# MLP stage of a windowed transformer block: second norm's scale folded into VectorE's product, its shift carried by x1, output lag ten to twelve

## Chip, cores and metric

The kernel runs on one core of a Trainium2 chip. The metric is the device time of one execution in microseconds (us). Times of instructions come from the hardware profiler's record of one execution.

## What is computed

The input x has the shape 8 x 128 x 128 x 32 in float32: 131,072 positions of 32 channels. One block of a windowed transformer is applied to it. Cut to what matters here:

```python
a = shifted_window_attention(x, ...)              # 4 x 4 windows, 4 heads
x = x + layernorm(a, norm1_g, norm1_b)            # this sum is x1
h = gelu(x @ fc1_w.T + fc1_b) @ fc2_w.T + fc2_b   # 32 -> 128 -> 32 channels
x = x + layernorm(h, norm2_g, norm2_b)
```

where layernorm(v, g, b) = (v - mean) / sqrt(var + 1e-5) * g + b over the 32 channels. The output has the shape of x.

## The kernel before, in words

The work is cut into 64 steps of 2,048 positions (`STEPS`). A step is a tile of 128 partitions (4 groups of 32 channels) by 512 columns (`COLS`). After a setup of some 27 us, in which weights are put into block form by small matmuls and VectorE copies, come two stages: the attention over all 64 steps, whose result x1 goes to DRAM (`x1_scratch`), then the MLP over all 64 steps. Each engine runs its own queue, written out in full: `mlp_loads` (SyncE, line 574), `mlp_pe` (TensorE, 601), `mlp_act` (ScalarE, 634), `mlp_dve` (VectorE, 660) and `mlp_pool` (GpSimd, 682) each say what one engine does in iteration t, and `schedule` (219) calls them for t = 0, 1, 2 and so on. The order within an engine is the order of these lines; engines meet only through semaphores, on which `wait` (210) waits. Below, "step s" is the data and "iteration t" the place in the queues.

In iteration t of the MLP stage

- SyncE loads x1 of step t + 4 from DRAM (`MLP_LEAD`, line 584), sends a finished group of roots to DRAM (594), and stores the output of step t - 11 (598);
- TensorE makes the hidden layer of step t in two pairs of matmuls (612), the second matmul of step t - 1 into `f_bank` (620, eight pieces in the profile), and adds the squares of step t - 2 into the variance bank by four small matmuls (629);
- ScalarE takes the two Gelus of step t (641) and the square of f of step t - 1 (646). After the last step of a group of six (`GROUP`) it loads the table for logarithms (653), takes the logarithm of the variances of the group (655) and the exponential (658), which gives 1/sqrt(var); the next Gelu loads its own table again;
- VectorE copies f of step t - 1 out of PSUM, with the centred bias of fc2 added (664), multiplies f of step t - 10 by the broadcast roots (670), and turns the output of step t - 11 into row order by four transposes (677);
- GpSimd broadcasts the roots of step t - 8 from DRAM over the channels (a DMA, `ROOT_LAG`, 690), and for step t - 10 (`MLP_LAG`) scales and shifts the product by the norm's g and b (697) and adds x1 (701).

Mean and centring need no instruction in the stage: the weights of fc2 are centred in the setup. The roots go by way of DRAM because a row per group of channels has to be spread over 32 partitions. The buffers: `m_x` and `m_f` hold 18 steps, `m_r` (broadcast roots) 3, `m_t` (product) and `m_y` (sum) 2, `root` and its copy in DRAM 3 groups. The broadcast for step s waits until the product of step s - 3 is done (its buffer), and stands in GpSimd's queue behind the addition of step s - 3. In the profile most of these buffers have the name `placed`, since they lie in a tensor of the attention stage; `x_scratch` is x1 in DRAM and `fc_b` a bias of the MLP.

```python
# mlp_dve, line 667 on
wait(eng, f"r_in{w}", ...)                    # broadcast of this step has landed
wait(eng, "mz_done", t - MLP_LAG - 1)
nc.vector.tensor_tensor(m_t[...], m_f[...], m_r[:, w, :], ALU.mult)
# mlp_pool, line 693 on
nc.gpsimd.tensor_scalar(m_z, m_t[:, u, :], chan[:, G2:G2 + 1], chan[:, B2:B2 + 1], ALU.mult, ALU.add)
nc.gpsimd.tensor_tensor(m_y[:, u, :], m_z, m_x[...], ALU.add)
```

Of the kernel before, what the change touches and what calls it, by code (L numbers as in the profile page):

```python
# [23 lines left out]
ALU = mybir.AluOpType  # L24
# [17 lines left out]
MLP_UNROLL = 18  # L42
GROUP = 6
MLP_LAG = 10
MLP_LEAD = 4
ROOT_LAG = 8
# [65 lines left out]
def window_block(nc, inputs, packed, place, out):  # L112
    ctx = ExitStack()
    with ctx:
# [24 lines left out]
        proj_b, fc2_b = sb("proj_b", [128, 1]), sb("fc2_b", [128, 1])  # L139
        ls_in, ls = sb("ls_in", [HEADS, 1]), sb("ls", [128, 1])  # L140
# [35 lines left out]
        def mlp_buf(n):  # L176
# [6 lines left out]
        m_x, m_f = sb("m_x", [128, MLP_UNROLL, COLS]), mlp_buf(MLP_UNROLL)  # L183
        hid = mlp_buf(2 * GROUPS)
        m_sq, m_r, m_t = mlp_buf(2), mlp_buf(3), mlp_buf(2)
        m_z = mlp_buf(1)[:, 0, :]
# [15 lines left out]
            m_in0 m_in1 m_in2 m_in3 m_in4 m_in5 sp_passed h_ready gelu_done f_ready f_copied msq_ready fold_done log_done root_ready  # L202
            root_out0 root_out1 root_out2 r_in0 r_in1 r_in2 pool_passed mt_done mz_done my_done y_ready y_out0 y_out1""".split()
# [307 lines left out]
        def attn_pool(eng, k, v):  # L511
# [52 lines left out]
        def group_of(k, v, lag):  # L564

            return MLP_UNROLL // GROUP * k + (v - lag) // GROUP

        def roots_due(t, v):

            if isinstance(t, int) and t >= STEPS:  # L570
                return t == STEPS + 1
            return v % GROUP == 1 and on(t, 2)

        def mlp_loads(eng, k, v):
            t = MLP_UNROLL * k + v
            if on(t, -MLP_LEAD):
                if isinstance(t, int) and t == -MLP_LEAD:
# [3 lines left out]
                wait(eng, "my_done", t + MLP_LEAD + 1 - MLP_UNROLL)  # L581
                eng.sem_inc(S["sp_passed"], 1)
                wait(eng, "h_ready", 2 * (t + MLP_LEAD + 1 - 6))
                eng.dma_start(m_x[:, (v + MLP_LEAD) % MLP_UNROLL, :],
                              x1_dram[bass.ds(t + MLP_LEAD, 1)].rearrange("o p n -> (o p) n")
                              ).then_inc(S[f"m_in{(v + MLP_LEAD) % 6}"], 16)
            if roots_due(t, v):
                m = group_of(k, v, 2)
                q = (v - 2) // GROUP % 3
                wait(eng, "root_ready", m + 1)  # L590
                if isinstance(t, int):

                    wait(eng, "mt_done", GROUP * (m - 1))
                eng.dma_start(root_dram[q].rearrange("x (j n) -> j x n", n=128), root[:, q, :]).then_inc(S[f"root_out{q}"], 16)
            if on(t, MLP_LAG + 1):
                u = (v - MLP_LAG - 1) % 2
                wait(eng, "y_ready", t - MLP_LAG)
                eng.dma_start(y_steps[bass.ds(t - MLP_LAG - 1, 1)].rearrange("o p f -> (o p) f"), Y[:, u, :]
                              ).then_inc(S[f"y_out{u}"], 16)

        def mlp_pe(eng, k, v):
            t = MLP_UNROLL * k + v
            if on(t, 0):
                wait(eng, f"m_in{v % 6}", 16 * (3 * k + v // 6 + 1))
                for p in range(2):
                    if isinstance(t, int) and t == 0 and p == 1:
# [4 lines left out]
                    for g in (2 * p, 2 * p + 1):  # L611
                        mm = nc.tensor.matmul(h_pair(2 * v + p)[:, g % 2, :], w1[32 * g:32 * g + 32, :],  # L612
                                              m_x[32 * g:32 * g + 32, v % MLP_UNROLL, :], start=True, stop=True)
                    mm.then_inc(S["h_ready"], 1)
            if on(t, 1):

                wait(eng, "gelu_done", 2 * t)
                wait(eng, "f_copied", t - 1)
                for g in range(GROUPS):
                    mm = nc.tensor.matmul(f_bank[32 * g:32 * g + 32, :], w2[:, :], hid[:, 4 * ((v - 1) % 2) + g, :],  # L620
                                          start=True, stop=True, skip_group_check=True)
                mm.then_inc(S["f_ready"], 1)
            if on(t, 2):

                n = (v - 2) % GROUP
                wait(eng, "msq_ready", t - 1)
                wait(eng, "log_done", group_of(k, v, 2))
                for j in range(4):
                    mm = nc.tensor.matmul(var_bank[32 * j:32 * j + 32, :], cst["c_fold"][:, 32 * n:32 * n + 32],
                                          m_sq[:, v % 2, j * 128:(j + 1) * 128], start=(n == 0), stop=True,  # L630
# [3 lines left out]
        def mlp_act(eng, k, v):  # L634
            t = MLP_UNROLL * k + v
            if on(t, 0):
                for p in range(2):
                    wait(eng, "h_ready", 2 * t + p + 1)
                    wait(eng, "f_ready", t - 1)
                    first = 4 * (v % 2) + 2 * p  # L640
                    nc.scalar.activation(hid[:, first:first + 2, :], h_pair(2 * v + p), ACT.Gelu, bias=fc1_b[:, 0:1]  # L641
                                         ).then_inc(S["gelu_done"], 1)
            if on(t, 1):
                wait(eng, "f_copied", t)
                wait(eng, "fold_done", t - 2)
                nc.scalar.activation(m_sq[:, (v - 1) % 2, :], m_f[:, (v - 1) % MLP_UNROLL, :], ACT.Square
                                     ).then_inc(S["msq_ready"], 1)
            if roots_due(t, v):

                m = group_of(k, v, 2)  # L650
                q = (v - 2) // GROUP % 3
                last = isinstance(t, int) and t >= STEPS
                nc.scalar.preload_act_table_set("natural_log_exp_and_others")
                wait(eng, "fold_done", STEPS if last else GROUP * (m + 1))
                nc.scalar.activation(log_var[:, :], var_bank, ACT.Ln, bias=ln_eps[:, 0:1]).then_inc(S["log_done"], 1)
                wait(eng, "log_done", m + 1)
                wait(eng, f"root_out{q}", 16 * (k + (v - 2) // MLP_UNROLL))
                nc.scalar.activation(root[:, q, :], log_var[:, :], ACT.Exp, scale=-0.5).then_inc(S["root_ready"], 1)

        def mlp_dve(eng, k, v):  # L660
            t = MLP_UNROLL * k + v
            if on(t, 1):
                wait(eng, "f_ready", t)
                nc.vector.tensor_scalar(m_f[:, (v - 1) % MLP_UNROLL, :], f_bank, fc2_b[:, 0:1], None, ALU.add  # L664
                                        ).then_inc(S["f_copied"], 1)
            if on(t, MLP_LAG):
                w = (v - MLP_LAG) % 3
                wait(eng, f"r_in{w}", 16 * (MLP_UNROLL // 3 * k + (v - MLP_LAG) // 3 + 1))
                wait(eng, "mz_done", t - MLP_LAG - 1)
                nc.vector.tensor_tensor(m_t[:, (v - MLP_LAG) % 2, :], m_f[:, (v - MLP_LAG) % MLP_UNROLL, :], m_r[:, w, :],  # L670
                                        ALU.mult).then_inc(S["mt_done"], 1)
            if on(t, MLP_LAG + 1):
                u = (v - MLP_LAG - 1) % 2
                wait(eng, "my_done", t - MLP_LAG)
                wait(eng, f"y_out{u}", 16 * pair(k, v, MLP_LAG + 1, MLP_UNROLL))
# [198 lines left out]
```

## Time and profile before

| what | us |
|---|---|
| median of three timed runs | 1093.18 (1084.83 to 1096.35) |
| the profiled execution | 1088.28 |
| its span | 1086.4 |
| TensorE busy | 959.6 (88%) |
| VectorE busy | 894.3 (82%) |
| GpSimd busy | 838.6 (77%) |
| ScalarE busy | 723.7 (67%) |
| attention stage, about | 27 to 812 |
| MLP stage, about | 812 to 1086 |

The shares are means over stages with different limits. In rows of a timeline the columns are start, duration, engine, line, operation, out<-in, count and, in brackets, idle time of the engine just before with what ended it. PE is TensorE, DVE VectorE, ACT ScalarE, POOL GpSimd and SPq the queue of SyncE.

### The profile page before, as it was taken

Reading aid. Unit: us, or ns where it says so; the run is one execution under the profiler, and the core shown is the slowest. Engines: PE = TensorE matmul, PEld = TensorE weight load, DVE = VectorE, ACT = ScalarE, POOL = GpSimd, SP = SyncE. Lnnn points to the kernel's source line nnn. Section 1 sums busy time; section 2 is a strip of 40 time slices with the busy share of each in tenths; the row PEclk is TensorE's granted clock in tenths of the full one; section 3 lists DMA queues with packets and bytes.
Section 4 is the critical chain, followed back from the end, with each engine's and each line's share of the span. In section 5 each row is a group of like instructions: output and inputs, shape, how many; then the busy total and the mean of one; then the engine's idle time right before and its main releaser. Section 6 shows DMA issues by size and latency. Waiting matters only on the chain.

```text
span 1086.4 us, 30059 instructions
## 1 busy us (share of the span) xinstructions
PE 959.6 (88%) x11162; PEld 495.4 (46%) x11162; DVE 894.3 (82%) x1897; ACT 723.7 (67%) x1073; POOL 838.6 (77%) x1097
## 2 busy tenths in 40 slices
PE   2899999999999999999999999999848889887860
PEld 1455555555555555555555555555523222222210
DVE  1699999999999999999999999999851577776766
ACT  0566666666766666666666666666537989888860
POOL 4588888888888888888888888888830477677777
PEclk9999999999999999999999999999987988889875
DMA  5222222222222222222222222222113567777654
GB/s 46 51 48 80 61 66 68 75 63 64 82 61 63 71 74 62 65 82 61 65 66 78 62 66 74 68 64 73 42 40 117 167 204 220 217 224 219 201 171 155
DMA packets 80532, 104.19 MB, mean 96 GB/s; under 512 B 33764, under 2 KB 35204, under 8 KB 80388
## 3 DMA queue, kind: packets, MB, share of 16 engines
q1 hardware_dynamic: 62420, 85.37, 27.7%
q0 software_dynamic: 17584, 16.90, 5.5%
q8 instruction: 90, 1.47, 0.6%
q14 instruction: 54, 0.44, 0.1%
q10 hardware_dynamic: 384, 0.00, 0.0%
HBM read 51.04 MB, written 34.28 MB: 79 GB/s over the span
## 4 chain that ended last, share of the span: by engine, by line
PE 49%; DVE 12%; issue 12%; ACT 11%; DMA 8%; POOL 6%; SPq 1%; POOLq 0%; DVEq 0%; ACTq 0%
PE bank L274 14%; DMA placed<-root_scratch 8%; PE bank L339 6%; PE bank L331 6%; PE bank L294 6%; PE bank L317 5%; PE bank L324 5%; DVE PT L407 4%; ACT r_a L394 4%; DVE smax L456 4%; ACT r_a L396 4%; POOL m_y L701 3%; PE bank L612 2%; POOL placed L697 2%; PE bank L620 1%
## 5 line engine op out<-in xcount | busy, mean ns | idle before, releaser
L541 POOL TENSOR_SCALAR placed<-kn,const_sb 128x512 f32<-128x512 f32 x512 | 343.0, 692 | 7.9 <-DVE kn L498 7.9
L274 PE MATMUL bank<-placed,PT 128*32 128x144 f32 x4096 | 152.6, 289 | 22.1 <-DVE PT L407 6.0
L519 POOL TENSOR_TENSOR o_sum<-OT 128x256 f32<-128x256 f32 x128 | 94.0, 734 | 99.9 <-DVE OT L439 99.9
L274 PEld LDWEIGHTS bank<-placed,PT 128*32 128x32 f32 x4096 | 116.4, 110 | 86.3 <-issue 59.8
L641 ACT ACTIVATE placed<-bank,fc_b 128x1024 f32<-128x1024 f32 x128 | 135.4, 1114 | 13.3 <-PE bank L612 13.0
L294 PEld LDWEIGHTS bank<-placed,qm 128*32 128x32 f32 x4096 | 104.0, 109 | 80.1 <-issue 80.1
L294 PE MATMUL bank<-placed,qm 128*32 128x128 f32 x4096 | 138.4, 276 | 0.0
L612 PE MATMUL bank<-m_x,w 32*128 32x512 f32 x512 | 111.7, 732 | 17.8 <-DMA m_x<-x_scratch 9.3
L530 POOL TENSOR_SCALAR qm<-qn,rows_scale 128x512 f32<-128x512 f32 x128 | 88.2, 701 | 26.6 <-DVE qn L486 23.1
L664 DVE TENSOR_SCALAR placed<-bank,fc_b 128x512 f32<-128x512 f32 x64 | 46.5, 727 | 65.8 <-PE bank L620 65.8
L428 DVE TENSOR_TENSOR On<-bank,rdenm 128x256 f32<-128x256 f32 x256 | 94.4, 408 | 2.3
L439 DVE STREAM_TRANSPOSE OT<-On 128x512 f32<-128x512 f32 x128 | 91.1, 711 | 4.4
L385 ACT ACTIVATE r_k<-bank,norm_bias 128x512 f32<-128x512 f32 x64 | 44.0, 688 | 74.7 <-PE bank L331 74.7
L462 DVE TENSOR_TENSOR P<-bank,smax 128x512 f32<-128x512 f32 x128 | 88.5, 691 | 4.4
L620 PE MATMUL bank<-placed,w 128*32 128x512 f32 x512 | 77.9, 683 | 12.8 <-DVE placed L664 12.6
L373 ACT ACTIVATE r_q<-bank,norm_bias 128x512 f32<-128x512 f32 x64 | 44.0, 688 | 67.7 <-PE bank L317 67.6
L690 POOL DMA_DIRECT2D placed<-root_scratch x64 | 44.9, 701 | 57.2 <-DMA root_scratch<-root 57.2
L407 DVE STREAM_TRANSPOSE PT<-P 128x512 f32<-128x512 f32 x128 | 87.9, 687 | 0.7 <-ACT P L350 0.5
L456 DVE TENSOR_REDUCE smax<-bank 128x32 f32<-128x512 f32 x128 | 87.0, 680 | 0.0
L701 POOL TENSOR_TENSOR m_y<-placed,m_x 128x512 f32<-128x512 f32 x64 | 81.7, 1277 | 5.7
L554 POOL TENSOR_TENSOR x<-ln_z,xT 128x512 f32<-128x512 f32 x64 | 81.5, 1273 | 5.3
L350 ACT ACTIVATE P<-P 128x512 f32<-128x512 f32 x128 | 79.2, 619 | 7.4 <-DVE P L462 7.4
(106 smaller groups left out, 1890.3 us busy)
## 6 DMA issues: line engine op xcount, KB each, us to landing
X<-x SPq DMA_DIRECT2D x64, 256.0 KB, 2.8
placed<-v_sb SPq DMA_DIRECT2D x512, 32.0 KB, 2.0
x_scratch<-x SPq DMA_DIRECT2D x64, 256.0 KB, 2.2
m_x<-x_scratch SPq DMA_DIRECT2D x64, 256.0 KB, 4.4
placed<-root_scratch POOLq DMA_DIRECT2D x64, 256.0 KB, 6.1
y<-Y SPq DMA_DIRECT2D x64, 256.0 KB, 4.3
root_scratch<-root SPq DMA_DIRECT2D x11, 64.0 KB
const_sb<-constants SPq DMA_DIRECT2D x1, 639.5 KB
```

The lines of the kernel that those rows point to most:

```text
L274: mm = nc.tensor.matmul(bank[32 * g:32 * g + 32, 6 + n // 2, (n % 2) * VW:(n % 2 + 1) * VW], PT[:, st * 128 + g * 32:st * 128 + g * 32 + 3 ...
L294: mm = nc.tensor.matmul(s_ps[half][32 * jw:32 * jw + 32, cols(n)], qm[:, u, w, :, :].rearrange("p b n -> p (b n)"), kblk[:, u, w, :], star ...
L407: nc.vector.transpose(PT[:, cols], P[:, cols]).then_inc(S["pt_ready"], 1)
L428: last = nc.vector.tensor_tensor(On[:, half, n * 256:(n + 1) * 256].rearrange("p (n h d) -> p n h d", n=2, d=HD), bank[:, 6 + n, 0:2 * VW] ...
L439: nc.vector.transpose(OT[:, half, :], On[:, half, :]).then_inc(S["ot_ready"], 1)
L456: nc.vector.tensor_reduce(smax[:, half, :], s_ps[half].rearrange("p (c m) -> p c m", m=N), AX_X, ALU.max).then_inc(S["max_done"], 1)
L519: nc.gpsimd.tensor_tensor(o_sum[:, half * 256:(half + 1) * 256].rearrange("p (w n) -> p w n", n=N), o[:, 0], o[:, 1], ALU.add).then_inc(S[ ...
L541: last = nc.gpsimd.tensor_scalar(kblk[:, v % 2, :, j * N:(j + 1) * N], kn[:, v % 2, :].rearrange("p (w m) -> p w m", m=N), cst["c_mask_row ...
L612: mm = nc.tensor.matmul(h_pair(2 * v + p)[:, g % 2, :], w1[32 * g:32 * g + 32, :], m_x[32 * g:32 * g + 32, v % MLP_UNROLL, :], start=True, ...
L620: mm = nc.tensor.matmul(f_bank[32 * g:32 * g + 32, :], w2[:, :], hid[:, 4 * ((v - 1) % 2) + g, :], start=True, stop=True, skip_group_check ...
L641: nc.scalar.activation(hid[:, first:first + 2, :], h_pair(2 * v + p), ACT.Gelu, bias=fc1_b[:, 0:1]).then_inc(S["gelu_done"], 1)
L701: nc.gpsimd.tensor_tensor(m_y[:, u, :], m_z, m_x[:, (v - MLP_LAG) % MLP_UNROLL, :], ALU.add).then_inc(S["my_done"], 1)
```

## The change

Five things are done.

1. GpSimd's scaling (697) and its buffer `m_z` go. VectorE's product becomes one instruction that multiplies f by the scale g of the norm and by the roots, and GpSimd only adds x1.
2. The shift b of the second norm is carried by x1: the first norm's shift in the attention stage becomes `x1_shift`, the sum of both shifts. As x1 also feeds the MLP, the bias of fc1 is lowered by fc1_w times b in the setup (one more matmul, two small VectorE instructions, one wait of VectorE on itself).
3. `MLP_LAG` goes from 10 to 12 and `ROOT_LAG` from 8 to 10.
4. The root's write to DRAM waits for products of one group less: `GROUP * (m - 2)` in place of `GROUP * (m - 1)`.
5. The queues are written with one counter t; the increments of `sp_passed` and of GpSimd's `carrier` go in the MLP stage. The rings keep their 18 steps.

```diff
-MLP_UNROLL = 18
+F_RING, X_RING = 18, 18
-MLP_LAG = 10
+MLP_LAG = 12
-ROOT_LAG = 8
+ROOT_LAG = 10
...
-                nc.gpsimd.tensor_scalar(ln_z[:, :], ln_t[:, :], chan[:, G1:G1 + 1], chan[:, B1:B1 + 1],
+                nc.gpsimd.tensor_scalar(ln_z[:, :], ln_t[:, :], chan[:, G1:G1 + 1], x1_shift[:, 0:1],
                                         ALU.mult, ALU.add).then_inc(S["z_done"], 1)
...
+        def group_due(t):
+            s = t - 2
+            return s // GROUP if 0 <= s < STEPS and (s % GROUP == GROUP - 1 or s == STEPS - 1) else None
...
+        def mlp_loads(eng, t):
+            s = t + MLP_LEAD
...
+                wait(eng, "my_done", s + 1 - X_RING)
+                wait(eng, "h_ready", 2 * (s - 5))
...
+            m = group_due(t)
+            if m is not None:
                 wait(eng, "root_ready", m + 1)
-                    wait(eng, "mt_done", GROUP * (m - 1))
+                wait(eng, "mt_done", GROUP * (m - 2))
...
+        def mlp_dve(eng, t):
...
+            s = t - MLP_LAG
+            if 0 <= s < STEPS:
+                wait(eng, f"r_in{s % 3}", 16 * (s // 3 + 1))
+                wait(eng, "my_done", s - 1)
+                nc.vector.scalar_tensor_tensor(m_t[:, s % 2, :], m_f[:, s % F_RING, :], chan[:, G2:G2 + 1],
+                                               m_r[:, s % 3, :], ALU.mult, ALU.mult).then_inc(S["mt_done"], 1)
...
+        def mlp_pool(eng, t):
+            s = t - ROOT_LAG
+            if 0 <= s < STEPS:
+                m, n = s // GROUP, s % GROUP
+                wait(eng, f"root_out{m % 3}", 16 * (m // 3 + 1))
+                wait(eng, "mt_done", s - 2)
+                eng.dma_start(m_r[:, s % 3, :],
+                              root_dram[m % 3, GROUPS * n:GROUPS * n + GROUPS, :].unsqueeze(1).broadcast_to([GROUPS, C, COLS])
+                              ).then_inc(S[f"r_in{s % 3}"], 16)
+            s = t - MLP_LAG
+            if 0 <= s < STEPS:
+                wait(eng, "mt_done", s + 1)
+                wait(eng, "y_ready", s - 1)
+                nc.gpsimd.tensor_tensor(m_y[:, s % 2, :], m_t[:, s % 2, :], m_x[:, s % X_RING, :], ALU.add
                                         ).then_inc(S["my_done"], 1)
...
+            nc.tensor.matmul(bank[:, 1, 2:3], w_src[:, 3 * C:3 * C + HIDDEN], chan_in[:, B2:B2 + 1], **one)
...
-            nc.vector.tensor_copy(chan[:, :], bank[:, 0, 0:8])
+            nc.vector.tensor_copy(chan[:, :], bank[:, 0, 0:8]).then_inc(S["cols_ready"], 1)
+            dve.wait_ge(S["cols_ready"], 1)
...
+            nc.vector.tensor_tensor(x1_shift[:, :], bank[:, 0, B1:B1 + 1], chan[:, B2:B2 + 1], ALU.add)
+            nc.vector.tensor_tensor(fc1_b[:, :], fc1_b[:, :], bank[:, 1, 2:3], ALU.subtract)
```

## Rows read from the trace of the kernel before

**Rows 1.** TensorE's granted clock in 40 slices of the span, in tenths.

```profile
PEclk9999999999999999999999999999987988889875
```

**Rows 2.** Busy time by stretch; the first column is start:end, last DMA share, GB/s.

```profile
core 0: us, PE busy (x) PEld busy (x) DVE busy (x) ACT busy (x) POOL busy (x), PEclk, DMA share, GB/s
829.38:841.89 12.51, 12.51 (x124) 4.84 (x120) 3.75 (x5) 12.51 (x16) 0.00 (x0) 1.00 0.23 65
...
862.36:1040.76 178.40, 148.89 (x1160) 48.16 (x1152) 129.50 (x289) 152.03 (x177) 129.29 (x145) 0.88 0.73 216
...
1055.50:1086.40 30.90, 0.00 (x0) 0.00 (x0) 19.00 (x48) 0.00 (x0) 23.60 (x26) 0.50 0.48 161
```

**Rows 3.** ScalarE's timeline: a pause for roots, the next pause, the last root.

```profile
842.14 1.28 ACT L653 ACT_TABLE_LOAD   x1
...
845.46 2.12 ACT L641 ACTIVATE placed<-bank,fc_b 128x1024 f32<-128x1024 f32 x2
...
851.19 0.63 ACT L646 ACTIVATE placed<-placed 128x512 f32<-128x512 f32 x1 [1.09 <-DVE placed L664]
...
862.36 1.28 ACT L653 ACT_TABLE_LOAD   x1
...
1055.15 0.31 ACT L658 ACTIVATE root<-log_var 128x128 f32<-128x128 f32 x1
```

**Rows 4.** Waits from 862.36 to 1040.76: total us, times, longest.

```profile
DVE placed L670 <- DMA placed<-root_scratch: 22.6, 22, 2.2
ACT placed L646 <- DVE placed L664: 21.5, 24, 2.0
POOL placed L690 <- DMA root_scratch<-root: 21.3, 8, 3.6
```

**Rows 5.** Timeline of all engines in the group after 973 us.

```profile
975.45 0.53 SPq L594 DMA_DIRECT2D root_scratch<-root  x1
...
979.73 0.70 POOL L690 DMA_DIRECT2D placed<-root_scratch  x1 [3.24 <-DMA root_scratch<-root]
...
982.96 1.24 DVE L677 STREAM_TRANSPOSE Y<-m_y 128x128 f32<-128x128 f32 x4 [1.17 <-POOL m_y L701]
...
992.34 0.69 DVE L670 TENSOR_TENSOR placed<-placed 128x512 f32<-128x512 f32 x1 [0.69 <-DMA placed<-root_scratch]
```

**Rows 6.** GpSimd's timeline, one scaling and one addition.

```profile
965.37 0.77 POOL L697 TENSOR_SCALAR placed<-placed,chan 128x512 f32<-128x512 f32 x1 [0.94 <-DVE placed L670]
966.23 1.27 POOL L701 TENSOR_TENSOR m_y<-placed,m_x 128x512 f32<-128x512 f32 x1
```

**Rows 7.** VectorE's timeline beside it: one step and the start of the next.

```profile
963.77 0.75 DVE L664 TENSOR_SCALAR placed<-bank,fc_b 128x512 f32<-128x512 f32 x1 [1.23 <-PE bank L620]
964.44 0.68 DVE L670 TENSOR_TENSOR placed<-placed 128x512 f32<-128x512 f32 x1
...
966.20 0.72 DVE L664 TENSOR_SCALAR placed<-bank,fc_b 128x512 f32<-128x512 f32 x1
966.82 1.22 DVE L670 TENSOR_TENSOR placed<-placed 128x512 f32<-128x512 f32 x1
```

**Rows 8.** Line 690, the 64 broadcasts: from issue to landing.

```profile
DMA to landing us min/median/max: 5.1/6.1/7.9
```

**Rows 9.** Group of line 505 over the span: count, busy us, mean ns, idle before.

```profile
L505 DVE SCALAR_TENSOR_TENSOR ln_t<-bank,proj_b,r_a 128x512 f32<-128x512 f32 x64 | 48.0, 751 | 16.9 <-ACT r_a L396 16.9
```

**Rows 10.** TensorE's timeline before and after a pause for roots.

```profile
951.03 1.07 PE L620 MATMUL bank<-placed,w 128*32 128x512 f32 x8 [1.45 <-DVE placed L664]
...
958.06 1.94 PE L620 MATMUL bank<-placed,w 128*32 128x512 f32 x8
...
960.35 2.09 PE L612 MATMUL bank<-m_x,w 32*128 32x512 f32 x8
```

**Rows 11.** VectorE's timeline after the last activation: first and last of eight products.

```profile
1058.29 1.40 DVE L670 TENSOR_TENSOR placed<-placed 128x512 f32<-128x512 f32 x1 [0.70 <-DMA placed<-root_scratch]
...
1079.30 1.05 DVE L670 TENSOR_TENSOR placed<-placed 128x512 f32<-128x512 f32 x1 [0.71 <-DMA placed<-root_scratch]
```

**Rows 12.** TensorE's timeline in the setup, a matmul with one column.

```profile
22.20 0.57 PE L763 MATMUL bank<-chan,const_sb 128*128 128x1 f32 x2
```

More of the change, by code:

```diff
@@ L139, in window_block @@
         proj_b, fc2_b = sb("proj_b", [128, 1]), sb("fc2_b", [128, 1])
+        x1_shift = sb("x1_shift", [128, 1])
         ls_in, ls = sb("ls_in", [HEADS, 1]), sb("ls", [128, 1])
@@ L639, in mlp_act @@
                     wait(eng, "f_ready", t - 1)
-                    first = 4 * (v % 2) + 2 * p
-                    nc.scalar.activation(hid[:, first:first + 2, :], h_pair(2 * v + p), ACT.Gelu, bias=fc1_b[:, 0:1]
+                    first = 4 * (t % 2) + 2 * p
+                    nc.scalar.activation(hid[:, first:first + 2, :], h_pair(2 * t + p), ACT.Gelu, bias=fc1_b[:, 0:1]
                                          ).then_inc(S["gelu_done"], 1)
[L643 to L652, printed above, removed]
+            s = t - 1
+            if 0 <= s < STEPS:
+                wait(eng, "f_copied", s + 1)
+                wait(eng, "fold_done", s - 1)
+                nc.scalar.activation(m_sq[:, s % 2, :], m_f[:, s % F_RING, :], ACT.Square).then_inc(S["msq_ready"], 1)
+            m = group_due(t)
+            if m is not None:
@@ L653, in mlp_act @@
                 nc.scalar.preload_act_table_set("natural_log_exp_and_others")
-                wait(eng, "fold_done", STEPS if last else GROUP * (m + 1))
+                wait(eng, "fold_done", min(GROUP * (m + 1), STEPS))
                 nc.scalar.activation(log_var[:, :], var_bank, ACT.Ln, bias=ln_eps[:, 0:1]).then_inc(S["log_done"], 1)
                 wait(eng, "log_done", m + 1)
-                wait(eng, f"root_out{q}", 16 * (k + (v - 2) // MLP_UNROLL))
-                nc.scalar.activation(root[:, q, :], log_var[:, :], ACT.Exp, scale=-0.5).then_inc(S["root_ready"], 1)
@@ L660, in mlp_dve @@
[L660 to L664, printed above, removed]
-                                        ).then_inc(S["f_copied"], 1)
[L666 to L675, printed above, removed]
+                wait(eng, f"root_out{m % 3}", 16 * (m // 3))
@@ new lines, in mlp_act @@
+                nc.scalar.activation(root[:, m % 3, :], log_var[:, :], ACT.Exp, scale=-0.5).then_inc(S["root_ready"], 1)
+        def mlp_dve(eng, t):
+            s = t - 1
+            if 0 <= s < STEPS:
+                wait(eng, "f_ready", s + 1)
+                nc.vector.tensor_scalar(m_f[:, s % F_RING, :], f_bank, fc2_b[:, 0:1], None, ALU.add
+                                        ).then_inc(S["f_copied"], 1)
+            s = t - MLP_LAG
+            if 0 <= s < STEPS:
+                wait(eng, f"r_in{s % 3}", 16 * (s // 3 + 1))
+                wait(eng, "my_done", s - 1)
+                nc.vector.scalar_tensor_tensor(m_t[:, s % 2, :], m_f[:, s % F_RING, :], chan[:, G2:G2 + 1],
+                                               m_r[:, s % 3, :], ALU.mult, ALU.mult).then_inc(S["mt_done"], 1)
+            s = t - MLP_LAG - 1
+            if 0 <= s < STEPS:
+                wait(eng, "my_done", s + 1)
+                wait(eng, f"y_out{s % 2}", 16 * (s // 2))
@@ L736, in _ @@
             schedule(sp, lambda k, v: attn_loads(sp, k, v), ATTN_UNROLL, 4)
-            for first in range(-MLP_LEAD, 0):
-                mlp_loads(sp, -1, MLP_UNROLL + first)
-            schedule(sp, lambda k, v: mlp_loads(sp, k, v), MLP_UNROLL, MLP_LAG + 2)
+            for t in range(-MLP_LEAD, STEPS + MLP_LAG + 1):
+                mlp_loads(sp, t)
             for u in range(2):
@@ L771, in _ @@
             schedule(pe, lambda k, v: attn_pe(pe, k, v), ATTN_UNROLL, 3)
-            schedule(pe, lambda k, v: mlp_pe(pe, k, v), MLP_UNROLL, 2)
+            for t in range(STEPS + 2):
+                mlp_pe(pe, t)
         @block.scalar
@@ L786, in _ @@
             schedule(act, lambda k, v: attn_act(act, k, v), ATTN_UNROLL, 3)
-            schedule(act, lambda k, v: mlp_act(act, k, v), MLP_UNROLL, 2)
+            for t in range(STEPS + 2):
+                mlp_act(act, t)
         @block.vector
@@ L849, in _ @@
             schedule(dve, lambda k, v: attn_dve(dve, k, v), ATTN_UNROLL, 4)
-            schedule(dve, lambda k, v: mlp_dve(dve, k, v), MLP_UNROLL, MLP_LAG + 2)
+            for t in range(STEPS + MLP_LAG + 1):
+                mlp_dve(dve, t)
         @block.gpsimd
@@ L856, in _ @@
             schedule(pool, lambda k, v: attn_pool(pool, k, v), ATTN_UNROLL, 3)
-            schedule(pool, lambda k, v: mlp_pool(pool, k, v), MLP_UNROLL, MLP_LAG + 2)
+            for t in range(STEPS + MLP_LAG):
+                mlp_pool(pool, t)
 def kernel(**inputs):
```

109 lines of the change are left out of this document (36 added, 73 removed).

## The prediction

> **What bounds the kernel now.** I read the profile in this order. First the slices of the span: TensorE's granted clock is full for about three quarters of it, through the attention stage, and starts to fall and rise where the MLP stage begins [rows 1]. The change touches the attention stage only in one scalar address, so everything is decided in the MLP stage. Next the table by stretches [rows 2]: five steps before the first roots (12.51 us, 2.50 a step) show ScalarE busy the whole time; in the eight full groups of six steps between 862.36 and 1040.76 it is busy 152.03 of 178.40; and after the last activation 30.90 us remain in which only outputs are finished. So the stage's floor is ScalarE's, and something keeps it from that floor.
>
> ScalarE's own timeline gives the floor [rows 3]. A group of six steps costs six times 2.50 plus the pause for the roots: two table loads, a logarithm and an exponential, from 842.14 to the next Gelu at 845.46, 3.32 us. That is 15.0 + 3.3, say 18.4 us. The measured group is 178.40/8 = 22.3 us, 3.9 above the floor.
>
> The waits of the same stretch say who takes the 3.9 [rows 4]. ScalarE's square waits 21.5 us for VectorE's copy of f, 2.7 a group. VectorE for its part waits 22.6 us for the broadcasts of the roots, and GpSimd 21.3 us, 2.7 at each of the eight groups, for the roots to come to DRAM. One group shows how these hang together [rows 5]: SyncE sends the roots at 975.45; GpSimd, which is at the broadcast for a step only eight behind, stands until 979.73, and behind it in its queue stand the scaling and the addition of steps whose products are long there; VectorE's transposes then lack m_y (1.17 us before 982.96), the copy of f behind them is late, and the ring of three broadcast buffers runs behind for the rest of the group (0.69 us of waiting again at 992.34). In other groups TensorE's clock takes its part as well (below).
>
> **The change part by part.** The path of one output step is: broadcast lands, VectorE product, GpSimd scaling, GpSimd addition; and the broadcast three steps on is issued right behind the addition. VectorE's transposes follow beside it.
>
> GpSimd's scaling goes, 64 instructions of 0.77 us [rows 6]. GpSimd is not the bound, so its busy time is not the gain; the gain is on this loop. Now product, hand-over (965.12 to 965.37, [rows 6, 7]), scaling, hand-over and addition take 0.70 + 0.25 + 0.77 + 0.09 + 1.27 = 3.1 us, and the broadcast lands 6.1 us after its issue (5.1 to 7.9, [rows 8]): 9.2 us for three steps, 3.05 a step. Afterwards 0.70 + 0.25 + 1.27 + 6.1 = 8.3 us, 2.8 a step or 16.6 a group, under the floor.
>
> The product becomes one VectorE instruction with a scalar and two tensors. No row shows it with both tensors in SBUF; the nearest are today's product, 0.68 us when nothing is in its way [rows 7], and the same kind of instruction in the attention stage with one tensor in PSUM, 751 ns [rows 9]. I take 0.70, the row of the same operands; between the ends lie 0.07 a step, 0.4 a group. VectorE's step (copy, product, four transposes) is 2.43 us, from 963.77 to 966.20 [rows 7], just under ScalarE's 2.50.
>
> The same rows show a collision: the product that begins at 966.82, while the addition of 966.23 (1.27 us) runs, takes 1.22 instead of 0.68, ending 0.54 behind the addition. Now this recurs in a lockstep: 0.25 + 0.77 + 0.09 + 1.27 + 0.54 = 2.9 us a step, since the scaling pushes the addition onto the next product. Without it the addition runs from 0.25 to 1.52 us after the product's end, beside the transposes and the copy, which fill VectorE from 965.12 to 966.82, 1.70 us; the next product starts behind it. The Trainium skill, SBUF — State Buffer, section "SBUF: two separate sides", states that a VectorE instruction with two SBUF inputs and a GpSimd one that reads SBUF exclude each other for a whole instruction. By that rule the new instruction collides just as the old one did, whenever it meets an addition; if it met one at each step, the sum would be the third rival's.
>
> The output lag goes from ten to twelve and the broadcast from eight to ten steps behind; the distance of two between them stays. The roots are in DRAM 4.3 us after SyncE sends them [rows 5], which is 3.3 - 1.3 = 2.0 us after the pause begins, so 6.3 after it. GpSimd's first broadcast of that group now comes two steps, 5 us, later in its queue, some 9 us after the pause begins. So the wait of 2.7 goes, and nothing queues behind it any more. What is late next is the ring: 8.3 us against three ScalarE steps of 7.5, 0.8 over, once a group, because the pause gives the ring 3.3 back. Of the 0.8 some 0.3 is hidden, since the square comes behind two Gelus (2.12) while second matmul (1.07) and copy (0.72) need 1.8 [rows 3, 7, 10]. I take 0.5, between 0 (it falls in the clock's loss, next paragraph) and, at a landing of 7.9 throughout, 10.1 - 7.5 - 0.3 = 2.3.
>
> What stays is the clock. At the pause TensorE waits for the logarithm and then for a Gelu, and it comes out of it at the lower of its two levels: the second matmul's eight pieces take 1.07 us before and 1.94 after it [rows 10]. ScalarE waits for that, 1.09 us at 851.19, in a group with hardly any output work [rows 3], and up to 2.0 at a time [rows 4]. The change leaves the wait for the logarithm as it is, so I keep 1.0 a group, with bounds 0 and 2.0. The group afterwards: 18.4 + 1.0 + 0.5 = 19.9 us, a gain of 2.4. The first group, 842.14 to 862.36, took 20.2 and gains 0.3. The last stretch, 1040.76 to the last root's end at 1055.46 [rows 2, 3], is pause, two steps, the last square behind its matmul, the roots, and the clock's 1.0: 3.3 + 5.0 + 2.6 + 2.0 + 1.0 = 13.9 against 14.7, so it gains 0.8.
>
> The price of the longer lag stands after the last activation. Eight products remain there now, started from 1058.29 to 1079.30, 3.0 us apart [rows 11]; ten will remain. With broadcasts landing in 5.5, between the least and the median, 0.70 + 0.25 + 1.27 + 5.5 = 7.7 for three, 2.6 each: nine intervals, 23.4, instead of seven, 21.0, plus 2.4; the last step lacks the scaling, minus 0.9; so plus 1.5. At the old rate it would be 9 x 3.0 - 21.0 - 0.9 = plus 5.1.
>
> The setup gets one more small matmul, its like 0.57 us long [rows 12], and on VectorE a wait on itself and two instructions of one column. Between nothing, if loads cover it, and twice the matmul I take plus 0.7. The column x1_shift replaces another of the same shape: 0. Loads of x run 16 steps ahead of the addition in a ring of 18, and their wait for my_done asks for an addition two iterations old: 0; if GpSimd fell further behind, SyncE's stores would stand behind a load, and the load's four steps of lead, 10 us, would cover it. Dropped increments and waits on SyncE and GpSimd: 0, as neither bounds.
>
> Sum: 0.7 - 0.3 - 8 x 2.4 - 0.8 + 1.5 = -18.1 us. The profiled execution took 1088.28 us (span 1086.4), the three timed runs 1084.83 to 1096.35 with a median of 1093.18; the mean of the four is 1090.7. The difference carries over: the forecast is 1090.7 - 18.1 = 1072.6.
>
> **The rivals.** (1) The clock holds through the pause and the ring hides in it: 18.5 a group, 11 us better, 1061. For it: two slices of the stage show nine tenths or more [rows 1]. Against: the others don't.
>
> (2) The broadcasts bound it. With 12% more steps a second the DMA share of 0.73 [rows 2] rises to 0.82, every landing goes to today's worst, 7.9, and the ring's 2.3 adds to the clock's 1.0: 21.7 a group, 14 us worse, and the end at its old rate 3.6 more: 1091. Half of that is as well possible, 1082. Against: the median landing at 0.73 is one microsecond over the least.
>
> (3) The collision stays at each step: 5 x 2.9 + 2.5 + 3.3 = 20.3 a group, 1076.
>
> (4) The group's time isn't the roots' at all and stays 22.3: only setup and lag are left, 0.7 + 5.1: 1096.
>
> (5) Slower by far: the clock. At its lower level a TensorE step is 2.09 + 1.94 [rows 10] and a little of the variance's, 4.3 us, 1.8 above ScalarE's. If TensorE, fed evenly by engines that are no longer late, works in short bursts between Gelus and stays down for three and a half steps of six, the group is 18.4 + 6.3 = 24.7 and the time 1090.7 + 8 x 2.4 + 2 = 1112; it decides from (22.3 - 18.4)/1.8 = 2.2 steps. Against: the slices stand at 0.8 and more, and the evenest stretch, 829 to 842, ran at full clock [rows 1, 2].
>
> **How the numbers follow.** Chances: forecast 0.50, (1) 0.12, (2) 0.18, (3) 0.08, (4) 0.07, (5) 0.05. The forecast's own range is 1066 to 1084 (clock loss 0.3 to 2.0, the end at either rate). The range 1058 to 1092 goes from a little under (1) to over (2), and leaves out (5), most of (4) and a little at the lower end. About 1%, 11 us, is what a measurement of this kernel can tell from no change. Faster: nearly all of the forecast, (1), (3) and a little of (2), 0.70; slower: (5) and a bit of (4), 0.06; same: 0.24.
>
> **What would show it.** Right: no wait of GpSimd's broadcast for the roots after the first group; table loads 19.4 to 20.9 us apart; ScalarE's waits for the copy down from 2.7 to about 1.5 a group; the product at 0.70 with few at 1.2; about 32.4 us after the last root. Wrong: products still waiting for broadcasts at most steps (2), table loads 22 apart (4), or a granted clock under 0.8 through the groups (5).

## The result, and the profile after

The changed kernel takes 1082.23 us (median of seven runs, 1080.76 to 1084.84) where the kernel before takes 1089.25 (seven runs). The ratio is 0.9916, 95% interval 0.9889 to 0.9943: faster by 7.0 us, where 18.1 were forecast. The profiled execution took 1084.84 us (span 1083.0), its slowest, 2.6 over its median; that of before was 1.0 under its own. So the two spans differ by 3.4 us only, and 3.4 + 2.6 + 1.0 gives the 7.0.

First the table by stretches after, with the columns of [rows 2]: first group, the eight full groups, last stretch, and what follows the last activation.

```profile
843.50:864.71 21.21, 18.85 (x148) 5.73 (x144) 6.24 (x10) 18.85 (x23) 4.37 (x6) 0.84 0.42 117
864.71:1035.60 170.89, 144.69 (x1160) 47.37 (x1152) 121.13 (x288) 150.30 (x177) 91.65 (x96) 0.89 0.75 222
1035.60:1050.05 14.45, 9.95 (x64) 2.57 (x56) 9.50 (x24) 11.11 (x14) 7.65 (x9) 0.63 0.41 131
1050.05:1083.00 32.95, 0.00 (x0) 0.00 (x0) 21.02 (x58) 0.00 (x1) 19.06 (x19) 0.50 0.53 182
```

Beside [rows 2, 3] they account for the spans:

| part | forecast | profiled |
|---|---|---|
| up to the first pause (842.14, now 843.50) | +0.7 | +1.4 |
| first group (20.22, now 21.21) | -0.3 | +1.0 |
| eight groups (178.40, now 170.89) | -19.2 | -7.5 |
| last stretch (14.70, now 14.45) | -0.8 | -0.25 |
| after the last root (30.94, now 32.95) | +1.5 | +2.0 |
| sum | -18.1 | -3.4 |

The groups carry the error: 170.89/8 = 21.36 us each, not 19.9. The waits of that stretch answer to [rows 4] (total us, times, longest).

```profile
ACT placed L638 <- DVE placed L652: 16.6, 13, 2.2
...
DVE placed L658 <- DMA placed<-root_scratch: 15.1, 15, 2.6
...
DVE Y L665 <- DMA y<-Y: 9.0, 9, 2.3
...
ACT placed L632 <- PE bank L602: 3.3, 5, 1.0
```

GpSimd's 21.3 us of waiting for the roots is gone. The products' wait for broadcasts fell by a third only, from 22.6 to 15.1, and the transposes have a wait that [rows 4] lack: the store of two steps ago has not yet left its Y buffer. The broadcasts by their line, over the whole span:

```profile
  DMA root_scratch<-root: 34.0, 1
...
DMA to landing us min/median/max: 5.3/6.7/8.8
```

The one wait of 34.0 us stands before the first broadcast, when GpSimd has nothing to do until the first roots come. The landing answers to [rows 8]: 6.1 before, 6.7 now, and more where it counts. This is the table of DMA issues in the eight groups (median us to landing last):

```profile
placed<-root_scratch POOLq DMA_DIRECT2D x48, 256.0 KB, 7.0
y<-Y SPq DMA_DIRECT2D x48, 256.0 KB, 5.2
m_x<-x_scratch SPq DMA_DIRECT2D x46, 256.0 KB, 6.1
```

In the same stretch of before, 862.36 to 1040.76, they took 6.3, 4.3 and 4.7. All three grew, for a DMA share that went from 0.73 to 0.75 [rows 2]. In the attention stage of this profile the load of X, as large, lands in 2.8 us. The Trainium skill, DMA: Bandwidth & Descriptors, section "Anatomy of one DMA — SWDGE (gpsimd) path", gives for a DMA that GpSimd issues a fixed 2 us plus the bytes at 436 GB/s; for 256 KB an estimate of 2.6. The load of X, though SyncE issues it, lands near that; the broadcasts, which GpSimd does issue, don't. Not all of that is traffic: the one issued at 863.08, when neither load nor store was under way, landed in 5.3 us, and from 865.0 to 866.6, with broadcasts alone, the DMA share was 0.23 at 95 GB/s. By that, some 1.7 of the 7.0 us come from what else is under way, and the rest is the broadcast's own.

ScalarE's timeline, to set beside [rows 3]:

```profile
843.50 1.28 ACT L641 ACT_TABLE_LOAD   x1
...
852.73 0.63 ACT L638 ACTIVATE placed<-placed 128x512 f32<-128x512 f32 x1 [1.26 <-DVE placed L652]
854.36 2.12 ACT L632 ACTIVATE placed<-bank,fc_b 128x1024 f32<-128x1024 f32 x2 [1.00 <-PE bank L602]
...
864.71 1.28 ACT L641 ACT_TABLE_LOAD   x1
...
873.99 0.63 ACT L638 ACTIVATE placed<-placed 128x512 f32<-128x512 f32 x1 [1.32 <-DVE placed L652]
```

The two waits behind the first pause are the clock's, with no output work beside them: 2.26 us, where before had 1.09 there and 0.28 at the group's end. That is nearly all of the first group's plus. In the eight groups ScalarE's waits in the first two steps behind a pause make 1.24 us a group (before some 1.5), later ones 1.25 (before some 1.6).

The product as one instruction, by its line, over the span; min, median and max in ns:

```profile
L658 DVE SCALAR_TENSOR_TENSOR placed<-placed,chan x64: 707/748/847, 861.0 to 1077.0; 128x512 f32<-128x512 f32 x64
```

Before, the 49 products of the groups had a mean of 896 ns, with 1.22 in the collisions [rows 7]. None is over 0.85 now: only 3 of the 64 meet an addition, each ending 0.55 behind it, where before 25 of those 49 met one. VectorE in the tail, beside [rows 11]:

```profile
1068.48 1.21 DVE L665 STREAM_TRANSPOSE Y<-m_y 128x128 f32<-128x128 f32 x4 [1.81 <-DMA y<-Y]
...
1074.14 1.21 DVE L665 STREAM_TRANSPOSE Y<-m_y 128x128 f32<-128x128 f32 x4 [1.92 <-DMA y<-Y]
```

From 1060 on every second step waits nearly 2 us for a Y buffer, and the product, addition and broadcast behind it move with it.

### The profile page after: what moved, and what is told of

Same layout as the page of the kernel before. It is cut to its first block, busy times and chain, and to the rows that moved or that the text cites. A ratio compares the mean times of both kernels' runs of the same rounds, so it can differ in the third digit from the quotient of the medians.

```text
span 1083.0 us, 29919 instructions
## 1 busy us (share of the span) xinstructions
PE 957.0 (88%) x11164; PEld 495.5 (46%) x11164; DVE 887.8 (82%) x1899; ACT 722.2 (67%) x1073; POOL 787.6 (73%) x1033
## 4 chain that ended last, share of the span: by engine, by line
PE 50%; ACT 14%; DVE 13%; issue 11%; DMA 8%; SPq 1%; POOL 1%; DVEq 0%; POOLq 0%; ACTq 0%
PE bank L274 14%; PE bank L339 6%; PE bank L331 6%; PE bank L294 6%; PE bank L317 5%; DMA y<-Y 5%; PE bank L324 5%; DVE PT L407 4%; ACT r_a L394 4%; DVE smax L456 4%; ACT r_a L396 4%; ACT placed L632 3%; PE bank L602 3%; DMA placed<-root_scratch 3%; DVE Y L665 2%
## 5 line engine op out<-in xcount | busy, mean ns | idle before, releaser
L665 DVE STREAM_TRANSPOSE Y<-m_y 128x128 f32<-128x128 f32 x256 | 78.6, 365 | 15.6 <-DMA y<-Y 15.2
```

Of the source, the lines that this page charges most:

```text
L665: last = nc.vector.transpose(Y[:, s % 2, i * 128:(i + 1) * 128], m_y[:, s % 2, i * 128:(i + 1) * 128].rearrange("p (w s r) -> p s r w", s= ...
```

## The experiments

Ratios are to the kernel before on the same chip, with 95% intervals; "groups" is the mean of the eight full groups between ScalarE's table loads in that run's profile (before 22.30, after 21.36), "tail" what follows the last root (30.9, 33.0).

### The lag alone

```diff
-MLP_LAG = 10
+MLP_LAG = 12
-ROOT_LAG = 8
+ROOT_LAG = 10
```

> The kernel before with the two lags of the change alone (output twelve, broadcast ten steps behind); GpSimd's scaling stays. Theory (the lag takes GpSimd's wait for the roots away, the scaling keeps the ring of broadcasts at 9.2 us for three steps): no wait for roots after the first group, groups of six 21.6 to 22.0 us against 22.3, the end after the last root 5 us longer; together 1088 to 1092 us, ratio to the kernel before about 1.00. Rival (the root wait was hidden behind the ring anyway and the lag only costs): groups stay at 22.3, ratio 1.004 to 1.008. Rival (the lag is the whole gain): ratio 0.992.

0.9971 (0.9951 to 0.9992), groups 21.70, tail 37.2. GpSimd's wait for the roots is gone from the groups, the products' wait for broadcasts stays at 16.8 us.

### The folded scale alone

The changed kernel with the lags of before (10 and 8).

> The changed kernel with the old lags (ten and eight): no GpSimd scaling, but GpSimd stands before the broadcasts until the roots are in DRAM. Theory (both edits have a share): the wait for roots is back at 2 to 3 us a group, groups 21.6 to 22.0, the end 2 to 3 us shorter than before; setup 1 us longer; ratio 0.994 to 0.998. Rival (the fold is the whole gain, the lag only a price at the end): ratio 0.988 to 0.990, faster than the changed kernel.

0.9948 (0.9931 to 0.9964), groups 21.90, tail 26.6; GpSimd waits 30.0 us for roots, the products 27.7 for broadcasts. The parts add up: 0.60 and 0.40 a group make 1.00 where both together gave 0.94, and in the tail the lag's +6.3 and the fold's -4.3 make the +2.0. Neither undoes the other; each is small by itself.

### Four Y buffers, or four root buffers

```diff
-        Y = sb("Y", [128, 2, COLS])
+        Y_two = sb("Y", [128, 2, COLS])
+        Y = [Y_two[:, 0, :], Y_two[:, 1, :], X[:, 0, :], X[:, 1, :]]
```

X is the attention stage's input buffer, free by then. In the second kernel:

```diff
-ROOT_LAG = 10
+ROOT_LAG = 9
-        m_sq, m_r, m_t = mlp_buf(2), mlp_buf(3), mlp_buf(2)
+        m_sq, m_r, m_t = mlp_buf(2), mlp_buf(4), mlp_buf(2)
```

> The changed kernel with four buffers for the output rows in place of two. Theory (after the change the store of Y has become what the end and some groups wait for, 15.2 us of VectorE's waits): no wait of the transposes for a store; after the last root 27 to 30 us in place of 33.0; groups 20.9 in place of 21.4; 1074 to 1077 us, ratio 0.985 to 0.988. Rival (the transfers as a whole set the pace, a freed buffer only moves the wait to the broadcast's landing): landings of broadcasts longer, the end no more than 1 us shorter, ratio 0.990 to 0.993 as the change.

> The changed kernel with four buffers for the broadcast roots in place of three and the broadcast nine steps behind in place of ten, so that it is issued one step earlier. Theory (ring of three broadcasts costs about 18 us of waits, of which a good half reaches ScalarE): VectorE's wait for broadcasts under 5 us in the eight groups, groups 20.6 to 20.9 in place of 21.4, the end as the change; 1076 to 1079, ratio 0.987 to 0.989. Rival (the wait moves to the store of Y or to the longer landings): VectorE's wait for stores rises by as much, ratio 0.991 to 0.993.

Four Y buffers: 0.9914 (0.9889 to 0.9940), groups 20.47. Four root buffers: 0.9943 (0.9924 to 0.9962), groups 21.03. Both profiles have shorter groups than the changed kernel's, and neither ratio is told apart from its, so that the rivals were nearer than the theories. Their waits in the groups say why. With four Y buffers:

```profile
DVE placed L659 <- DMA placed<-root_scratch: 18.4, 22, 2.7
```

With four root buffers:

```profile
DVE Y L665 <- DMA y<-Y: 24.8, 19, 3.8
```

Each ring, relieved, hands the wait to the other: 15.1 went to 18.4, and 9.0 to 24.8. With four root buffers the broadcast also comes a step earlier in GpSimd's queue, which waits for roots again, 19.2 us.

### Both rings deepened

The two edits together.

> The changed kernel with four output buffers and four broadcast buffers (the broadcast nine steps behind). Theory (the two rings take turns, so that mending one only moved the wait to the other): with both mended VectorE waits under 5 us in all in the eight groups, groups 20.0 to 20.4, the end 27 to 29 us; ratio 0.981 to 0.986. Rival (the transfers' common pace, whatever the buffers): landings longer again, the end 32 us, ratio 0.990 to 0.992.

0.978 (0.9758 to 0.9802), 1066.52 us, groups 20.09, tail 26.8: faster than both kernels. The eight groups in the table by stretches:

```profile
863.98:1024.66 160.68, 140.77 (x1156) 46.06 (x1152) 121.61 (x289) 149.46 (x177) 92.33 (x97) 0.90 0.82 234
```

Their waits:

```profile
POOL placed L677 <- DMA root_scratch<-root: 35.6, 8, 6.2
...
ACT placed L639 <- DVE placed L653: 6.3, 6, 1.3
ACT placed L633 <- PE bank L603: 4.2, 5, 1.0
DVE placed L659 <- DMA placed<-root_scratch: 2.2, 3, 1.0
```

The landings are longer than in any run above (7.7 us for the broadcast, share 0.82), and the wait for them is all but gone. GpSimd waits longer for the roots than before the change (35.6 us against 21.3), and it is the fastest kernel so far: the biggest wait in the list is not the one that counts. Of ScalarE's 10.5 us, 9.5 stand in the two steps behind a pause, where the clock is low, 1.2 a group. The other 0.98 comes behind one late addition of GpSimd's, after 6.18 us of waiting for roots:

```profile
895.00 2.32 DVE L659 SCALAR_TENSOR_TENSOR placed<-placed,chan 128x512 f32<-128x512 f32 x1
895.47 1.29 POOL L684 TENSOR_TENSOR m_y<-placed,m_x 128x512 f32<-128x512 f32 x1
```

The product of 0.75 took 2.32 and ended 0.56 behind the addition. So the folded instruction collides as the old one did when it meets an addition; here 8 of 64 do.

### No pause

```diff
-            if m is not None:
+            if m is not None and m < 3:
```

with the waits for the later roots left out to match.

> The changed kernel without the logarithm and exponential of all groups but the first three (their roots are used again): that part of the computation is left out. Theory (the clock falls only because of the pause, and behind ScalarE the output's rings at about 2.9 a step are next): granted clock at full from the fourth group on, 17.0 to 17.8 us for six steps, VectorE waiting for broadcasts or stores at most steps. Rival (the clock falls by the uneven feeding of TensorE, pause or not): granted clock under 0.95 and 18.1 (21.4 less the pause's 3.3) or more. If neither ring nor clock holds it: 15.1.

0.9825 (0.9798 to 0.9852). The stretch from 905 to 1020 us, 35 steps, in the table by stretches:

```profile
905.00:1020.00 115.00, 93.09 (x842) 35.75 (x838) 89.29 (x210) 90.86 (x105) 66.77 (x71) 0.99 0.82 247
```

Its waits:

```profile
ACT placed L638 <- DVE placed L652: 23.9, 22, 2.3
...
DVE placed L658 <- DMA placed<-root_scratch: 19.8, 22, 2.2
DVE Y L665 <- DMA y<-Y: 5.4, 8, 2.0
```

The clock is full, ScalarE is busy 2.6 us a step, and a step takes 115/35 = 3.29. The ring of three broadcasts by the prediction's formula, with the landing of this run, 7.5, is (0.75 + 0.25 + 1.27 + 7.5)/3 = 3.26. So the formula holds, and the pauses, not the steps, bring the clock down. Six steps take 19.7 us, longer than the 17.0 to 17.8 expected: by the formula the 2.9 a step goes with a landing of 6.4.

### Half a broadcast

```diff
-                eng.dma_start(m_r[:, s % 3, :],
+                eng.dma_start(m_r[:, s % 3, 0:COLS // 2],
```

> The changed kernel with broadcasts of half the columns (the other half of the product is computed with what lies in the buffer): half of the broadcast's bytes are left out. Theory (a landing is mostly a fixed time): landing of the broadcast 0.7 us shorter at most, groups 20.9 to 21.2. Rival (the three transfers of a step hold each other up): landings of broadcast, store and load 1.5 us shorter and more, VectorE's waits for them nearly gone, groups 20.1 to 20.5.

0.9775 (0.9748 to 0.9801), groups 19.63, tail 27.8. The issues in the groups:

```profile
y<-Y SPq DMA_DIRECT2D x48, 256.0 KB, 3.2
m_x<-x_scratch SPq DMA_DIRECT2D x46, 256.0 KB, 4.4
placed<-root_scratch POOLq DMA_DIRECT2D x48, 128.0 KB, 4.7
```

The stores and loads carry the same bytes as in the changed kernel and land 2.0 and 1.7 us earlier, because the broadcast takes half. The transfers hold each other up; with the broadcast halved, two Y buffers and three root buffers are enough.

### TensorE kept busy in the pause

```diff
+            if t < STEPS and group_due(t - 1) is not None:
+                for g in range(4):
+                    nc.tensor.matmul(h_pair(2 * t + 2)[:, g % 2, :], ...)
```

and two more one iteration later, written beside the variances; these begin new sums in that bank, so the variances, and with them the roots, come out different.

> The changed kernel with a few more matmuls, whose results nothing reads, in TensorE's two gaps of the pause for roots. Theory (TensorE's idleness there lowers its clock, and the lower clock costs ScalarE about 1.2 us a group in the two steps behind it): granted clock 0.97 and more through the groups, no wait of 1.3 us of the first square behind the pause, groups 20.0 to 20.4, ratio 0.980 to 0.985. Rival (the clock falls for another reason): clock 0.89 as now, groups 21.3 to 21.8, ratio 0.992 to 0.996.

0.9937 (0.9910 to 0.9965), groups 21.04. The clock stood at 0.96 in the groups instead of 0.89, and the waits of some 1.3 us behind the pauses went in seven of the eight; the products waited 20.1 us for broadcasts instead of 15.1. In the fifth group, 944.63 to 968.80, the clock fell all the same (0.73 from 946.65 on), and ScalarE lost 5.1 us; the other seven take 20.59 on the mean, 0.8 less than the changed kernel's. So in this profile a held clock is worth something even where the rings bind; but it didn't hold throughout, and no gain over the changed kernel shows in the times, 1075 to 1091 us.

The same on top of both rings, the two matmuls now adding to unread columns, so that the variances stand:

> Run: four Y buffers and four root buffers (as in the run with both), and small matmuls added in TensorE's gaps around the pause; what they compute goes unread, and the output is unchanged. Theory: with both output rings deep enough, the step behind the pause at the lower clock is what is left of the group's loss, about 1.3 us a group; with TensorE kept busy the granted clock of the groups is 0.97 or more, ScalarE's waits for VectorE's copy fall under 1 us in all, the groups take 18.8 to 19.2 us instead of 20.1, and the ratio to the kernel before is 0.968 to 0.971. Rival, the transfers bind by now (DMA share 0.82 in the run with both): landings grow further, the waits for DMA return, groups stay at 19.8 to 20.1 us and the ratio at 0.976 to 0.980.

0.9695 (0.9660 to 0.9729), 1058.42 us, groups 19.18: the fastest version. Its groups in the table by stretches:

```profile
865.12:1018.53 153.41, 149.96 (x1252) 56.79 (x1248) 123.27 (x286) 148.98 (x176) 92.19 (x96) 1.00 0.90 244
```

ScalarE's timeline, the table loads of two pauses in a row:

```profile
865.12 1.28 ACT L650 ACT_TABLE_LOAD   x1
...
883.74 1.28 ACT L650 ACT_TABLE_LOAD   x1
```

883.74 - 865.12 = 18.62 us, without a wait of ScalarE: the floor, 0.2 over the 18.4 of the prediction. With the rings mended the clock counts, 0.9 a group of the 1.3 expected. Broadcasts land in 8.3 and are waited for again, 6.6 us in the eight groups, but that is not what ScalarE still lacks. Its five waits, 3.7 us in all, each come behind a stand of GpSimd's, four of them for roots; the longest:

```profile
932.02 0.69 POOL L685 DMA_DIRECT2D placed<-root_scratch  x1 [6.35 <-DMA root_scratch<-root]
...
935.94 0.63 ACT L647 ACTIVATE placed<-placed 128x512 f32<-128x512 f32 x1 [1.43 <-DVE placed L661]
```

Three of the five come by a product that meets the late addition and takes 1.63 to 1.97 us.

### The deep rings without the fold

The kernel before, with four buffers in either ring and the broadcast seven steps behind:

> Run: the kernel before (GpSimd scales, lags ten and eight) with four Y buffers and four root buffers, the broadcast seven steps behind. Theory: the scaling on GpSimd and the collision of product and addition hold about 2.9 us a step and the wait for the roots remains, so deeper rings bring only a part: groups of 20.8 to 21.3 us instead of 22.3, ratio 0.986 to 0.990. Rival, the rings were all that held the kernel before, and folding the scale adds nothing once they are deep: groups of 20.1 us and a ratio of 0.978, as the changed kernel with both rings deepened.

1.007 (1.0048 to 1.0092): slower than the kernel before, and neither theory had that. Groups 23.08. GpSimd waits 45.6 us for roots (21.3 before, with the broadcast one step later in its queue), and between the pauses the kernel runs like this, rows of VectorE and GpSimd together:

```profile
974.41 0.71 DVE L665 TENSOR_SCALAR placed<-bank,fc_b 128x512 f32<-128x512 f32 x1
974.44 1.27 POOL L703 TENSOR_TENSOR m_y<-o_sum,m_x 128x512 f32<-128x512 f32 x1
975.03 1.22 DVE L671 TENSOR_TENSOR placed<-placed 128x512 f32<-128x512 f32 x1
...
975.65 0.70 POOL L692 DMA_DIRECT2D placed<-root_scratch  x1
...
976.50 0.77 POOL L699 TENSOR_SCALAR o_sum<-placed,chan 128x512 f32<-128x512 f32 x1
...
977.36 1.27 POOL L703 TENSOR_TENSOR m_y<-o_sum,m_x 128x512 f32<-128x512 f32 x1
977.96 1.21 DVE L671 TENSOR_TENSOR placed<-placed 128x512 f32<-128x512 f32 x1
```

Each step takes 2.92 us; the product begins while an addition runs and ends 0.54 us behind it (974.44 + 1.27 = 975.71; 975.03 + 1.22 = 976.25). This is the lockstep of 2.9 us that the prediction drew from one pair [rows 6, 7], now at 39 of the 48 products of the groups; it agrees with what the Trainium skill, SBUF — State Buffer, section "SBUF: two separate sides", says of two such instructions, that they exclude each other. In the kernel before the products waited for broadcasts 22 times in its eight groups [rows 4] and 25 of 49 met an addition; here one product waits. But the collision hardly sets the 2.92: GpSimd's own addition, issue of the broadcast and scaling are 1.27 + 0.70 + 0.77 = 2.74 us, one behind the other. The prediction's sum for the lockstep left the issue out, so that its 2.9 fits partly by luck. A GpSimd that has no time to spare in a step can't make up for its wait: six steps of 2.92 and 45.6/8 = 5.7 us of waiting are 23.2, near the 23.08 measured. The same kernel with the output 12 steps behind and the broadcast nine takes nearly all of the wait away, with 3.9 us left:

```diff
-MLP_LAG = 10
+MLP_LAG = 12
-ROOT_LAG = 7
+ROOT_LAG = 9
```

> Run: the kernel before with four Y buffers and four root buffers (as the run that came out 0.7% slower than the kernel before) and with the output 12 steps behind and the broadcast nine, where that run had ten and seven. What is left to tell it from the changed kernel with both rings deepened is GpSimd's scaling. Theory: that run lost twice, by the wait for the roots (50.5 us in 200) and by a lockstep of 2.92 us a step in which every product meets an addition and takes 1.2 us; the longer lag takes the first away and leaves the second, so the products still take about 1.2 us on the mean, groups take 20.3 to 21.0 us, and the ratio is 0.983 to 0.990. Rival, the lockstep comes only from GpSimd catching up behind the wait for the roots: products at 0.7 to 0.8 us, groups of 20.1 us, a ratio of 0.978, and the folded scale is worth nothing once the lag is 12 and the rings are deep.

0.990 (0.9873 to 0.9928), groups 20.58, tail 38.0. The products in the groups:

```profile
L671 DVE TENSOR_TENSOR placed<-placed 128x512 f32<-128x512 f32 x48 | 51.1, 1064 | 0.0
```

A mean of 1064 ns, so the collision stays without the wait for roots. Against 0.978 with the scale folded, the fold, with the small items 4 and 5 of the change, is worth 1.2% once the rings are deep (0.5% alone when they were not), and most of it lies in the tail: 38.0 against 26.8 us. There the products are 3.13 us apart, and GpSimd fills them: addition 1.58, issue 0.70, scaling 0.77.

### Both rings deepened, and the wait for the roots gone

```diff
-MLP_LAG = 12
+MLP_LAG = 13
-ROOT_LAG = 9
+ROOT_LAG = 10
```

> Run: four Y buffers and four root buffers, but the lag is 13 and the broadcast ten steps behind, where the run with both had 12 and nine. GpSimd's wait for the roots (35.6 us in the run with both) should go. Theory: with rings this deep that wait costs nothing, so groups take 20.0 to 20.2 us, the end after the last root is 2.5 us longer, and the ratio is about 0.980. Rival, the wait still costs: groups of about 19 us and a ratio of 0.970 to 0.973.

0.9794 (0.9757 to 0.9831), groups 19.64, tail 28.6. The groups came out between the two, the ratio as the theory had it: they are 3.6 us shorter in all, the longer tail takes 1.8 back, and in the ratio nothing is left that can be told from the run with lag 12. Nor are the 3.6 the wait's: ScalarE's waits fell from 10.5 to 6.9, all of them now behind pauses, and of that only the 0.98 above stood behind GpSimd's wait. The rest is the clock (0.92 in these groups, 0.90 with lag 12). Lag 13 with TensorE kept busy, where the wait for roots costs ScalarE 3.7 us, was not run.

## Why the prediction was right in its direction and short in size

**The step that failed** is "what is late next is the ring", the term of 0.5 us a group. Two things were wrong with it. Its landing was 6.1 us, the median of before, though the change was to speed the groups up and all three streams with them. With the 7.0 measured and a product of 0.75, the prediction's own formula gives 9.27 us for three steps: 3.09 a step, 18.5 a group, no slack under the floor, and 9.27 - 7.5 - 0.3 = 1.5 late instead of 0.5. In the profile ScalarE's waits outside the clock's two steps came to 1.25 a group, so the term explains half of the 1.46 by which a group missed the 19.9. And only one of the two output rings was in the sum. A Y buffer is free again after transposes and store: 1.21 + 5.2 = 6.4 us for two steps, 3.2 a step, slower still than the broadcasts; at the 4.3 of before it was 2.76. Deepening one ring hands the wait to the other, and deepening both takes it away, with groups of 20.09, near the 19.9 forecast. That is shown, and halving the broadcast showed what one transfer does to another.

**Steps of about the right size.** The clock's 1.0 a group was 1.24, and 2.26 in the first group, which the forecast had left at what it was but for a wait of 0.3. The floor of 18.4 was 18.6. The product at 0.70 was 0.75, 0.05 us a step. The setup's +0.7 was +1.0 in this pair of profiles (the first attention matmul starts at 28.42 instead of 27.41; over all profiles it starts at 27.2 to 27.8 with the old setup and at 28.0 to 28.4 with the new, 0.7 later on the mean). The tail's +1.5 was +2.0, near by luck: the working had nine intervals set by broadcasts, and the Y buffers set about half of them.

**Steps that held.** GpSimd's wait for the roots went; the collision went (no product over 0.85), and for the reason given, that the addition now runs beside transposes and copy. That the new instruction still collides when it does meet an addition was also right.

**The rivals.** (2), the broadcasts bound it, was nearest: landings grew, not to 7.9 but to 7.0, and the half of it, 1082, is the time measured. That the time fits so well is partly luck, as half of it would mean groups of 20.8, and 21.36 was measured; its reason is the right one, though not its place alone, since the stores bind as much. Against it the prediction had set that 0.73 of share cost a microsecond only; the next two hundredths of share cost 0.7 to 1.4. (1), a clock that holds and hides the ring, is out: the clock didn't hold, and where matmuls held it in seven groups these took 20.59, not 18.5. (3), the collision at each step, is out too: 3 of 64 products meet an addition; with the scaling left in and deep rings most do. (4) and (5) are out: the groups shortened, and the clock was 0.89 in them; one group in the run with TensorE kept busy, 24.17 us at a clock of 0.73, came near (5)'s 24.7.

**Open.** From the first attention matmul to the first Gelu's table load single profiles differ by up to 4 us (782.2 to 786.2), so the +0.4 of the first term beyond the setup isn't settled. Why the landings go up so steeply between shares of 0.73 and 0.90, from 6.3 to 8.3 us for the broadcast, was not taken apart further, nor why a broadcast alone takes 5.3 at a share of 0.23.

## What to carry to other kernels

When a change speeds a stage up, work out every ring in it, loads, broadcasts and stores alike, as (compute + landing)/buffers against the new step time, with landings taken longer than today's; a ring that just fits today becomes the next bound. Deepen all the rings that are near the bound at once, because one alone only passes the wait on, and take out with them what else holds the same loop: deep rings with GpSimd's full queue and its wait for the roots left in were slower than no change at all. When an engine's queue is summed up, the issue of its transfers belongs in the sum. A side cost such as the clock's is better mended behind the rings: alone it made no difference that the times show, behind them 0.9%.

## What the runs showed of the hardware

The time to landing of a 256 KB broadcast grows with what else is under way: 5.3 us alone, 6.3 at a DMA share of 0.73, 7.7 at 0.82, 8.3 at 0.90; halved to 128 KB, it landed in 4.7 and let stores and loads of the same size as ever land 1.7 to 2.0 earlier. VectorE and GpSimd settled into a pattern in which most products meet an addition (39 of 48, 1.22 us for 0.68) in the run where only one product waited for anything else. A folded product that met an addition ended 0.54 to 0.65 us behind it, even where it had begun first (2.32 us for 0.75). A few matmuls in TensorE's gaps kept its granted clock at 1.00 through eight groups where it had been 0.90, and in another run failed to in one of eight.
